# Slot attention in a fused kernel: four batches in one sweep, or two halves of two batches half a step apart

**Profile.** The page is one execution under the profiler, slowest core; times in us unless marked ns, Lnnn a source line. Parts: engine busy times, 40 slices in busy tenths (PEclk is TensorE's granted clock), DMA queues, the critical chain, the costliest instruction groups (busy, mean ns, idle before and its releaser), DMA issues. The chain is left out here.

```text
span 2491.4 us, 38433 instructions
## 1 busy us (share of the span) xinstructions
PE 2031.8 (82%) x14066; PEld 891.3 (36%) x14066; DVE 1720.5 (69%) x3208; ACT 1539.6 (62%) x1953; POOL 879.2 (35%) x1337
## 2 busy tenths in 40 slices
PE   2653899826889999999999999999999999986212
PEld 1332576611233343333333333333333333332101
DVE  6776111236678887888878887888888887742597
ACT  1342333204578878888788877887878887774133
POOL 4442000012334444444443444443544344322143
PEclk9776999957899999999999999999999999997655
DMA  1000101032333235333433224334433333311000
GB/s 47 1 1 0 35 1 34 0 80 52 68 78 74 63 65 106 86 79 79 84 84 86 66 69 87 85 79 87 86 82 78 79 80 76 66 27 27 25 0 17
DMA packets 147924, 144.41 MB, mean 58 GB/s; under 512 B 30807, under 2 KB 135699, under 8 KB 147731
## 3 DMA queue, kind: packets, MB, share of 16 engines
q1 hardware_dynamic: 147743, 142.05, 25.7%
HBM read 79.01 MB, written 60.51 MB: 56 GB/s over the span
## 5 line engine op out<-in xcount | busy, mean ns | idle before, releaser
L1363 ACT ACTIVATE big<-ps 128x1024 f32<-128x1024 f32 x960 | 955.4, 1026 | 259.9 <-PE ps L1148 239.5
L1549 DVE TENSOR_REDUCE smax<-ps 128x2 f32<-128x1024 f32 x768 | 921.8, 1221 | 268.5 <-PE ps L1137 262.8
L1184 PE MATMUL ps<-big,vaug 128*32 128x512 f32 x3072 | 415.6, 619 | 3.1 <-ACT big L1363 3.1
L1137 PE MATMUL ps<-k,q 49*128 49x512 bf16 x1536 | 295.3, 393 | 57.5 <-DVE smax L1549 33.2
L1148 PE MATMUL ps<-q,k 52*128 52x512 bf16 x1536 | 296.4, 389 | 10.6 <-DVE smax L1549 5.1
L1508 POOL CAST mparts<-smax 128x16 bf16<-128x16 f32 x96 | 19.0, 198 | 576.9 <-DVE smax L1549 576.9
L1137 PEld LDWEIGHTS ps<-k,q 49*128 49x128 bf16 x1536 | 72.8, 94 | 306.9 <-DVE smax L1549 104.5
L693 DVE SCALAR_TENSOR_TENSOR state<-ps,share,state 128x128 f32<-128x128 f32 x128 | 36.0, 344 | 200.3 <-PE ps L664 200.3
L1556 DVE TENSOR_REDUCE maxima<-ps 128x8 f32<-128x616 f32 x192 | 144.8, 795 | 37.6 <-PE ps L1171 36.0
L1262 PE MATMUL ps<-xnT,w 128*128 128x512 f32 x288 | 164.7, 658 | 1.7 <-ACT xnT L1400 1.7
L681 ACT ACTIVATE big<-ps 128x512 f32<-128x512 f32 x128 | 76.4, 597 | 143.0 <-PE ps L655 143.0
(11 more groups left out here) (270 smaller groups left out, 3068.4 us busy)
## 6 DMA issues: line engine op xcount, KB each, us to landing
q<-scratch_queries SPq DMA_DIRECT2D x48, 384.0 KB, 6.2
k<-scratch_keys SPq DMA_DIRECT2D x48, 384.0 KB
cq<-scratch_cross_queries SPq DMA_DIRECT2D x48, 384.0 KB, 5.8
scratch_queries<-rparts SPq DMA_DIRECT2D x24, 384.0 KB, 2.4
scratch_keys<-rparts SPq DMA_DIRECT2D x24, 384.0 KB, 2.6
scratch_cross_queries<-rparts SPq DMA_DIRECT2D x24, 384.0 KB, 2.5
scratch_queries<-rparts SPq DMA_DIRECT2D x24, 256.0 KB, 2.7
scratch_keys<-rparts SPq DMA_DIRECT2D x24, 256.0 KB, 3.1
```

The source lines that it names most:

```text
L1137: last = nc.tensor.matmul(out[:, u], m.q6[rows, v % 2, 2 * g + pr, qt * P:(qt + 1) * P], m.k6[rows, v % 2, 2 * g + pr, :], start=True, sto ...
L1184: last = nc.tensor.matmul(m.ps[32 * j:32 * j + 32, pv_bank, :], of_head(m.vaug, v % 2 * TB + kt, g, j), of_quad("self", q)[:, j, :], start ...
L1363: nc.scalar.activation(of_quad(kind, p // 2)[:, p % 2 * 2:p % 2 * 2 + 2, :], banks("exp" if kind == "self" else "cross exp", p), ACT.Exp, ...
L1549: nc.vector.tensor_reduce(m.smax[:, n % 2, qt, :, pr], banks("max", i), AX.X, ALU.max).then_inc(s_read["self"], 1)
```

**Old kernel.**

- time, median of 3 runs: 2503.09 us (2498.31 to 2505.89)
- the profiled execution's own time: 2493.11 us
- its span in the trace: 2491.4 us
- granted TensorE clock, mean of the span: 0.907
- busy: PE / DVE / ACT / POOL: 2031.8 / 1720.5 / 1539.6 / 879.2 us
- PE, DVE, ACT, POOL in 44.00 to 210.00 us, most of the slot steps: 99.92 / 118.06 / 67.77 / 76.63 us of 166.00

**Reference program.**

```python
scale = D ** (-0.5)
x_in = _ln(x, lnkv_g, lnkv_b)                  # the 77 context rows
k = x_in @ wk + bk
v = x_in @ wv + bv
slots = q_mu + jnp.exp(q_logsig) * noise
for _ in range(T):                             # T = 3
    prev = slots
    q = _ln(slots, lnq_g, lnq_b) @ wq + bq
    logits = jnp.einsum('bnd,bkd->bnk', k, q) / scale
    attn = jax.nn.softmax(logits, axis=-1) + EPS_ATTN
    attn = attn / jnp.sum(attn, axis=1, keepdims=True)
    upd = jnp.einsum('bnk,bnd->bkd', attn, v)
    slots = upd @ wu + bu + prev
    h = _ln(slots, lnm_g, lnm_b) @ w1 + b1
    slots = jax.nn.gelu(h, approximate=False) @ w2 + b2 + slots
    slots = _ln(slots + x_cls[:, None, :], lnp_g, lnp_b)
```

**Change tried.** Every operation stays, with its operands and semaphores; the order in each engine's program is new. Half 0 is batches 0 and 1, half 1 batches 2 and 3. In each pass of the loop half 1 does the end of step s - 1 and the beginning of step s, and half 0 the end of step s and the beginning of step s + 1. Ahead of the loop both halves do the queries of step 0, behind it half 1 does the end of the last step. The roots, gains and maxima follow the same scheme. In ScalarE's program one pass holds one run of gelus and two of exponentials, the second of which joins the first of the next pass.

```diff
--- before.py
+++ after.py
@@ -340,23 +340,47 @@
                                             start=False, stop=(t == TB - 1))
                 last.then_inc(out_ps, 1)
 
+            def front(s, half):
+                pair = (2 * half, 2 * half + 1)
+                for b in pair:
+                    turn(s, b, hat_q, turned_q)
+                for b in pair:
+                    queries(s, b)
+                for b in pair:
+                    similarities(s, b)
+
+            def updates(s, half):
+                for b in (2 * half, 2 * half + 1):
+                    update(s, b)
+
+            def turns(s, half):
+                for b in (2 * half, 2 * half + 1):
+                    turn(s, b, hat_m, turned_m)
+
+            def feed_forward(s, half):
+                pair = (2 * half, 2 * half + 1)
+                for b in pair:
+                    up(s, b)
+                for b in pair:
+                    down(s, b)
+
+            front(0, 0)
+            front(0, 1)
             for s in range(SLOT_STEPS):
-                for k in range(B + 2):
-                    if k < B:
-                        turn(s, k, hat_q, turned_q)
-                    if 1 <= k <= B:
-                        queries(s, k - 1)
-                    if k >= 2:
-                        similarities(s, k - 2)
-                for b in range(B):
-                    update(s, b)
-                for k in range(B + 2):
-                    if k < B:
-                        turn(s, k, hat_m, turned_m)
-                    if 1 <= k <= B:
-                        up(s, k - 1)
-                    if k >= 2:
-                        down(s, k - 2)
+                if s:
+                    turns(s - 1, 1)
+                updates(s, 0)
+                if s:
+                    feed_forward(s - 1, 1)
+                turns(s, 0)
+                feed_forward(s, 0)
+                if s:
+                    front(s, 1)
+                if s + 1 < SLOT_STEPS:
+                    front(s + 1, 0)
+                updates(s, 1)
+            turns(SLOT_STEPS - 1, 1)
+            feed_forward(SLOT_STEPS - 1, 1)
 
         @block.scalar
         def _(act):
@@ -385,21 +409,42 @@
                 act.wait_ge(h_ps, count(s, b))
                 nc.scalar.activation(m.qT[:, b, :], m.ps[:, 2 * b + 1, :], ACT.Gelu, bias=m.cols0[:, 9:10]).then_inc(h_sb, 1)
 
+            def front(s, half):
+                pair = (2 * half, 2 * half + 1)
+                for b in pair:
+                    gain(s, b, turned_q, 2, in_q)
+                for b in pair:
+                    query_bias(s, b)
+
+            def feed_forward(s, half):
+                pair = (2 * half, 2 * half + 1)
+                for b in pair:
+                    gain(s, b, turned_m, 4, in_m)
+                for b in pair:
+                    gelu(s, b)
+
+            front(0, 0)
+            front(0, 1)
             for s in range(SLOT_STEPS):
-                for k in range(B + 2):
-                    if k < B:
-                        gain(s, k, turned_q, 2, in_q)
-                    if 1 <= k <= B:
-                        query_bias(s, k - 1)
-                    if k >= 2:
-                        exponentials(s, k - 2)
-                for k in range(B + 2):
-                    if k < B:
-                        normal(s, k)
-                    if 1 <= k <= B:
-                        gain(s, k - 1, turned_m, 4, in_m)
-                    if k >= 2:
-                        gelu(s, k - 2)
+                if s:
+                    normal(s - 1, 2)
+                exponentials(s, 0)
+                exponentials(s, 1)
+                if s:
+                    normal(s - 1, 3)
+                    feed_forward(s - 1, 1)
+                normal(s, 0)
+                normal(s, 1)
+                feed_forward(s, 0)
+                if s:
+                    front(s, 1)
+                if s + 1 < SLOT_STEPS:
+                    front(s + 1, 0)
+                exponentials(s, 2)
+                exponentials(s, 3)
+            normal(SLOT_STEPS - 1, 2)
+            normal(SLOT_STEPS - 1, 3)
+            feed_forward(SLOT_STEPS - 1, 1)
 
         @block.gpsimd
         def _(pool):
@@ -429,21 +474,39 @@
                 chain.link(nc.gpsimd.tensor_tensor(hat, hat, m.rows0[:, 2:3, :].to_broadcast([P, TB, D]), ALU.mult))
                 nc.gpsimd.tensor_tensor(tiles(m.state, b), hat, m.rows0[:, 3:4, :].to_broadcast([P, TB, D]), ALU.add).then_inc(gained, 1)
 
-            for b in range(B):
-                root(0, b, moments_q, root_q)
+            def roots(s, half, moments, ready):
+                for b in (2 * half, 2 * half + 1):
+                    root(s, b, moments, ready)
+
+            def update_roots(s, half):
+                for b in (2 * half, 2 * half + 1):
+                    root_and_shift(s, b)
+
+            def first_gains(s, half):
+                for b in (2 * half, 2 * half + 1):
+                    last_gain(s, b)
+
+            roots(0, 0, moments_q, root_q)
+            roots(0, 1, moments_q, root_q)
             for s in range(SLOT_STEPS):
-                again = s + 1 < SLOT_STEPS
-                for b in range(B):
-                    root_and_shift(s, b)
-                for k in range(B + 2):
-                    if k < B:
-                        root(s, k, moments_p, root_p)
-                    if again and 2 <= k - 1:
-                        root(s + 1, k - 3, moments_q, root_q)
-                    if 1 <= k <= B:
-                        last_gain(s, k - 1)
-                if again:
-                    root(s + 1, B - 1, moments_q, root_q)
+                if s:
+                    update_roots(s - 1, 1)
+                update_roots(s, 0)
+                if s:
+                    roots(s - 1, 1, moments_p, root_p)
+                    last_gain(s - 1, 2)
+                    root(s, 0, moments_p, root_p)
+                    last_gain(s - 1, 3)
+                    root(s, 1, moments_p, root_p)
+                    roots(s, 1, moments_q, root_q)
+                else:
+                    roots(s, 0, moments_p, root_p)
+                first_gains(s, 0)
+                if s + 1 < SLOT_STEPS:
+                    roots(s + 1, 0, moments_q, root_q)
+            update_roots(SLOT_STEPS - 1, 1)
+            roots(SLOT_STEPS - 1, 1, moments_p, root_p)
+            first_gains(SLOT_STEPS - 1, 1)
 
         @block.vector
         def _(dve):
@@ -500,35 +563,49 @@
                                                    m.ps[:, 2 * b, :].rearrange("p (t d) -> p t d", t=TB), ALU.add))
                 moments(b).then_inc(moments_p, 1)
 
-            for k in range(B + 1):
-                if k < B:
-                    query_moments(0, k)
-                if k >= 1:
-                    normal(0, k - 1, root_q, hat_q)
+            def first_norm(s, half):
+                pair = (2 * half, 2 * half + 1)
+                for b in pair:
+                    query_moments(s, b)
+                for b in pair:
+                    normal(s, b, root_q, hat_q)
+
+            def softmax(s, half):
+                pair = (2 * half, 2 * half + 1)
+                for b in pair:
+                    maximum(s, b)
+                for b in pair:
+                    divide(s, b)
+
+            def updates(s, half):
+                for b in (2 * half, 2 * half + 1):
+                    add_update(s, b)
+
+            def outputs(s, half):
+                pair = (2 * half, 2 * half + 1)
+                for b in pair:
+                    add_output(s, b)
+                for b in pair:
+                    normal(s, b, root_p, hat_p)
+
+            first_norm(0, 0)
+            first_norm(0, 1)
             for s in range(SLOT_STEPS):
-                again = s + 1 < SLOT_STEPS
-                for k in range(B + 1):
-                    if k < B:
-                        maximum(s, k)
-                    if k >= 1:
-                        divide(s, k - 1)
-                for b in range(B):
-                    add_update(s, b)
-                for k in range(B + 1):
-                    if k < B:
-                        add_output(s, k)
-                    if again and k >= 3:
-                        query_moments(s + 1, k - 3)
-                    if k >= 1:
-                        normal(s, k - 1, root_p, hat_p)
-                if again:
-                    query_moments(s + 1, 2)
-                    normal(s + 1, 0, root_q, hat_q)
-                    query_moments(s + 1, 3)
-                    for b in range(1, B):
-                        normal(s + 1, b, root_q, hat_q)
-                else:
-                    dve.wait_ge(gained, count(s, B - 1))
+                if s:
+                    updates(s - 1, 1)
+                softmax(s, 0)
+                updates(s, 0)
+                if s:
+                    outputs(s - 1, 1)
+                outputs(s, 0)
+                if s:
```

(7 more changed lines are left out.)

**Forecast.** The prediction took VectorE, the slot stage's busiest engine, and latency waits as the bound: 58 + 58 + 50 + 27 = 193 us against 169.7, 23 more, less 2 for double-counted waits, giving 2524 us, range 2508 to 2539.

**Outcome.** The kernel now needs 1.3% more time.

The changed kernel takes 2533.23 us (4 runs, 2531.25 to 2537.36) against 2500.70 us for the kernel before beside it: 32.5 us more, ratio 1.0132 with a 95% interval of 1.0106 to 1.0158.

The account below looks back on a forecast made before the run.

Parts of the forecast that it names:

- a half step of filling and draining: Slot stage: half 1 stands still in step 0 and drains alone in step 2, as two halves run half a step apart.
- A full round: Slot stage, one round with both halves: 40 us of VectorE work and about 18 of waits, 58 against 56.6.
- Two batches hide less latency than four: Slot stage: with batches moved in halves of two, less of the waiting is hidden than with four; no size of its own.
- VectorE's work: Slot stage, a round with both halves: 40 us of VectorE work, as no operation is removed.
- The filling: Slot stage, from its start to half 1's first update: 58 us.
- The tail: End of the slot stage: update 3, chain 14, and 10 of outputs and gains, 27 us.
- The last round: Slot stage, the round without a next front: 50 us.
- the four terms: Slot stage: 58 + 58 + 50 + 27 = 193 us against 169.7, 23 us more.
- The 2 us taken off the sum for waits counted twice: Slot stage sum: 2 us subtracted from the 23 us more, for waits that may have been counted twice.

**Why the prediction was right, and where its terms were off.**

The forecast was 2524 us with a range of 2508 to 2539, slower with a chance of 0.79; measured are 2533.2 us, 32.5 above the kernel beside it where 21 were forecast.

**The main cause, a half step of filling and draining: right.** The kernel became slower because two halves a half step apart leave VectorE, the busiest engine of the slot steps, idle longer than the same two halves in phase. The prediction said that half 1 stands still in step 0 and drains alone at the end, and that this is paid on top of rounds that are no shorter than the steps before. With the same pairs of batches but both halves in phase, the kernel was only 7.0 us slower than before (ratio 1.0032) instead of 32.5: 25 us belong to the stagger. In the slot stage VectorE was idle for 74.5 us with the stagger and for 49.4 with the pairs in phase. With six slot steps instead of three the stage was 48.4 us longer in the new order than in the old, against 34.0 with three: by these single executions 19.5 us come once, however many steps there are, and 4.8 us with every step. The split is good to some 5 us, since TensorE's clock differed between these executions already in step 0; what comes once is 14 to 20 us. The prediction's own terms held 19 us that come once and 1.4 for each round. In the trace the once-only part shows as VectorE idle for 12.32 us in step 0 (at 81.07) and for 10.03 us at the end (237.90), each time for the feed-forward output of a half that has the chip to itself.

**A full round wins nothing on the 56.6 us of a step: right, but the two terms of the round missed in opposite directions.** The prediction took 40 us of VectorE work and 18 of waits, 58 in all. The full round measured 44.5 of work and 14.8 of waits, 59.3 in all. That the sum came within 1.3 us is in part luck. In the six-step kernels, at a lower granted clock (0.67 in the new round), the waits were 16.9 us, and 16.4 in a step of the old order. So the waits hardly shrink: the chain of one half does cover the other's feed-forward (the wait for its output falls from about 6 us to 1 or 2), but in-order queues give most of it back at other places. Half 1's exponentials stand on ScalarE behind half 0's next queries (5.48 and 5.23 us), and half 0's updates on TensorE behind half 1's transposes (3.75 us twice, of which 1.8 lie before the update's first matmul). The first of these is shown by a run: with half 1's softmax and updates put ahead of half 0's next queries the wait for the exponentials fell from 15.2 to 4.1 us over the stage, and the kernel took 23.6 to 26.4 us more than before instead of 32.5. The second is read from the trace, and no run moved it.

**"Two batches hide less latency than four": not so.** The prediction gave this as a second reason. With the pairs in phase VectorE was idle for 49.4 us of the stage, with the four batches in one sweep for 50.9. The 7.0 us that the pairs cost the kernel are matched by 7.2 us more of VectorE work.

**The step that was mis-sized: VectorE's work.** The prediction kept it at the 40 us a step of the old order. It is the same instructions, but the new order lays more of the row normalisations beside GpSimd's gains. A group of four that takes 1.11 us alone took 5.18 us there, twice in the stage, and the 96 of the stage 46.2 us instead of 37.4: 8.8 us that the sum did not have. The pairs alone account for 6.4 of them (43.8 us with the pairs in phase). The cause of the 5.18 us is shown: with GpSimd's gains held back until half 1's query rows were normalised they became 1.11 each time, with nothing else changed. The Trainium skill, "GPSIMD Engine Reference", section "Specifications", states that GpSimd shares its SBUF interfaces with VectorE, in contention with VectorE's instructions in a two-port mode or with two SBUF inputs. The stretch from 1.11 to 5.18 us beside the gains agrees with a shared interface; in which mode the normalisations ran, no run here shows. What the stretch costs the whole kernel is smaller than its sum. With half 1's softmax first, over five rounds, taking 8.4 us of VectorE work away made the kernel 3.2 us faster, with overlapping intervals; in the changed kernel itself one execution showed no gain behind step 0, where VectorE then waited for the gains, 5.5 us instead of 1.5, and TensorE's clock was lower as well.

**The rounds, term by term.** The filling was forecast at 58 us up to half 1's first update, and measured 59.7 up to half 1's first division. In this execution TensorE's clock was low in step 0: in two others with the same instructions up to there it was 55.4 and 55.9 us. The full round measured 59.3 against 58. The tail was forecast at 27 us to the last gain's end and measured 28.7, with 1.0 more to the next block's first sum. The last round missed most, 55.9 us against 50. The prediction took 8 us off it since no next queries follow, but then half 1's own logits have to be waited for (5.70 us at 218.89), right behind a normalisation of 5.18 us that held them up: from that normalisation's start to the first maximum 10.9 us passed, and 5.7 us with the gains held back. Together the four terms measured 203.7 us against 193.

**The 2 us taken off the sum for waits counted twice** had no ground; without them the forecast would have been nearer.

**What stays open.** TensorE's clock took a share that no run isolates. The stage's mean granted clock was 0.76 before and 0.70 after, and its 384 matmuls were busy 99.92 and 112.21 us, although nothing in them changed. "TensorE: Matmul & The Clock Gate" of the Trainium skill, section "What's actually happening", says that the throttled clock is the default and activity releases it; a half that runs alone leaves TensorE idle more, which fits, but in executions of the same instructions the clock also fell at different moments. No run took the clock away as a cause. The prediction also let the expert and layer stages stay as they are. From the slot stage's end on, the three traces without the stagger took 2272.5 to 2278.7 us and the seven with it 2277.6 to 2285.4; in five of the seven 3 us of that lie in the first 45 us, where TensorE's granted clock was 0.50 instead of 0.54. Whether the stagger costs something there stays open too.

**What to carry to other kernels.**

Staggering two halves of a loop hides one half's latency only in the full rounds, and adds a half round at either end. With three steps that is to be set against whatever a round saves; here it was 14 to 20 us against rounds that saved nothing. Before a reordering of in-order engines is judged, count the waits of the busiest engine over one full round on either side, since a wait that goes at one semaphore can return behind another queue, as it did here; and look at which operations of VectorE now run beside GpSimd's, as their time is not a constant.

**What the runs showed of the hardware that was not expected.**

- Four row normalisations on VectorE (128 x 128 f32 each) took 1.11 us alone, 3.13 beside one pair of GpSimd's gain passes and 5.18 beside two pairs of 1.26 us a pass. VectorE's moments are not stretched so: a group of four took 0.84 to 0.87 us beside a gain pass too. The gain passes themselves took 1.26 to 1.38 us with or without the normalisations: VectorE pays nearly all of it.
- TensorE's granted clock fell at different moments in executions whose instructions up to there are the same. The first feed-forward output of step 0 was waited for 12.32 us in the changed kernel, 10.85 us with the gains held back and 9.98 us with six steps, all of which run the same up to that point; between 70 and 85 us the clock was 0.50 in the first and 0.73 in the other two. Of the seven traces of the staggered order, which all run the same up to half 0's second output, three have that output at 84.89 to 85.43 us and four at 81.31 to 81.53. So a stage length from one execution can be off by some 4 us here, which is more than several of the effects that were looked for. What was read off from that output on, instead of from the stage's start, came nearer to the timed runs: 3.9 us against 3.2.
